# Router and shared feed-forward of the first layer: one loop body with routing a batch behind, against two unrolled streams with routing ahead

**Trace summary.** How to read it: one execution, slowest core, us unless ns; L and a number is a source line. 1 busy time by engine, 2 the same in 40 slices (tenths; PEclk the granted TensorE clock), 3 DMA queues, 4 the chain that set the end, 5 groups by cost and what they waited for, 6 DMA issues and landing times. The chain is left out here.

```text
span 2073.8 us, 26748 instructions
## 1 busy us (share of the span) xinstructions
PE 1621.7 (78%) x8992; PEld 1279.3 (62%) x8992; DVE 1276.2 (62%) x2584; ACT 884.3 (43%) x1533; POOL 632.6 (31%) x426
## 2 busy tenths in 40 slices
PE   5989897955999269999999635542399999999870
PEld 2434353513888268888888424432399999989870
DVE  4767676764675757777777489995234343343465
ACT  1675747561433135454444225432245343453320
POOL 4002020001144634333344456445211100111246
PEclk8989798986988679999999856765699999999985
DMA  8400000000011544444443411002213222122225
GB/s 293 178 1 2 1 0 0 1 1 30 1 41 41 188 137 152 150 138 140 139 148 117 148 54 54 28 34 72 93 37 91 75 92 75 41 85 75 77 71 165
DMA packets 116797, 169.27 MB, mean 82 GB/s; under 512 B 9960, under 2 KB 84584, under 8 KB 116592
## 3 DMA queue, kind: packets, MB, share of 16 engines
q1 hardware_dynamic: 104432, 134.75, 19.9%
q0 software_dynamic: 12288, 33.57, 5.0%
HBM read 106.10 MB, written 62.18 MB: 81 GB/s over the span
## 5 line engine op out<-in xcount | busy, mean ns | idle before, releaser
L2170 PE MATMUL ex_gp<-ex_hT,w_part 128*128 128x432 f32 x1152 | 249.4, 372 | 28.8 <-DVE ex_aT L2276 25.4
L2170 PEld LDWEIGHTS ex_gp<-ex_hT,w_part 128*128 128x128 f32 x1152 | 222.3, 196 | 44.4 <-DVE ex_aT L2276 31.3
L2199 PE MATMUL ex_yp<-ex_aT,w_part 128*128 128x432 f32 x1152 | 231.4, 360 | 0.0
L2228 ACT ACTIVATE ex_gp<-ex_gp 128x432 f32<-128x432 f32 x192 | 99.7, 519 | 297.8 <-PE ex_gp L2170 297.8
L2199 PEld LDWEIGHTS ex_yp<-ex_aT,w_part 128*128 128x128 f32 x1152 | 214.8, 188 | 8.7
L2276 DVE TENSOR_TENSOR ex_aT<-ex_gp,ex_aT 128x432 fp32r<-128x432 f32 x192 | 114.0, 606 | 134.9 <-ACT ex_aT L2232 134.9
L2136 POOL TENSOR_TENSOR w_part<-staging_all,w_part 128x2048 fp32r<-128x2048 f32 x14 | 63.8, 4580 | 377.4 <-ACT w_part L2224 377.4
L2031 DVE TENSOR_TENSOR ex_aT<-ex_a,ex_aT 128x512 fp32r<-128x512 f32 x92 | 160.2, 1741 | 2.3
L1969 PE MATMUL ex_dd<-ex_w_part,ex_aT 128*128 128x256 f32 x1104 | 143.5, 287 | 1.7
L1958 PE MATMUL ex_gp<-ex_hT,ex_w_part 128*128 128x512 f32 x552 | 142.1, 393 | 2.1 <-DVE ex_hT L2020 2.1
L1958 PE MATMUL ex_up<-ex_hT,ex_w_part 128*128 128x512 f32 x552 | 140.7, 391 | 0.0
(11 more groups left out here) (363 smaller groups left out, 3314.6 us busy)
## 6 DMA issues: line engine op xcount, KB each, us to landing
slots<-zero SPq DMA_DIRECT2D x70, 256.0 KB, 4.2
staging_all<-L_ffn_w SPq DMA_DIRECT2D x16, 1024.0 KB, 9.3
ex_rows<-slots SPq DMA_DIRECT2D x23, 512.0 KB, 4.0
y<-ex_ysb SPq DMA_DIRECT2D x23, 512.0 KB, 3.0
ex_rows<-slots SPq DMA_DIRECT2D x24, 432.0 KB
y<-ex_ysb SPq DMA_DIRECT2D x24, 432.0 KB
staging_all<-L_ffn_gate_w SPq DMA_DIRECT2D x12, 512.0 KB, 4.9
staging_all<-L_ffn_up_w SPq DMA_DIRECT2D x12, 512.0 KB, 5.9
```

What stands on the lines that cost most here:

```text
L2170: mm = pe.matmul(gp[f % NA][:, 0:BLK], w_part[s // NB1 % 2][:, pw, c:c + P], hT[:, ph, k, :], start=k == 0 and q == 0, stop=k == KD - 1 an ...
L2199: mm = pe.matmul(yp[j][:, 0:BLK], w[:, pw, c:c + P], aT[:, pa, k, :], start=k == 0 and q == 0, stop=k == FK - 1 and q == 2)
L2228: act.activation(gp[f % NA][:, 0:BLK], gp[f % NA][:, 0:BLK], ACT.Silu).then_inc(a_ready, 1)
```

**Old kernel.**

| | before |
|---|---|
| median of 3 runs | 2075.22 us |
| profiled execution, its own time | 2075.51 us |
| its span in the trace | 2073.8 us |
| TensorE busy (matmul) | 1621.7 us, 78% |
| VectorE busy | 1276.2 us, 62% |
| ScalarE busy | 884.3 us, 43% |
| GpSimd busy | 632.6 us, 31% |
| granted TensorE clock, mean share | 0.869 |

**Task.**

```python
h = _layernorm(x, axis=-1) * (1 + cb) + sb
x = x + gb * _L0_ffn_ref(h, ...)
# _L0_ffn_ref: 8 experts, TOP_K = 2, I = 512
shared = einsum(silu(einsum(x, shared_gate)) * einsum(x, shared_up), shared_down)
logits = einsum('bsh,eh->bse', x, router_w) + routing_bias
probs = sigmoid(logits)
scores, indices = top_k(probs, TOP_K)
scores = scores / sum(scores)
w = zeros((t, E_ROUTED)).at[arange(t)[:, None], idx].add(sc)
combined = einsum('tei,eih,te->th', silu(g) * u, down_w, w)
return shared + combined
```

**Modification.** The last batch's statistics and the norms leave the block before the stage; a block that only passes one semaphore stands in its place. The loop over batches is unrolled over the 8 groups. The routing of batch b now runs beside group 2b and its norm, its two router transposes and its scores beside group 2b - 1, so that the shared products get a transpose of their own. The routing's last part, which reads the rank counts from the two PSUM banks that the down projection uses next, stands behind the split of the next group's operand; the block table stands in the last group, and the first powers ahead of the first group. A token's normalised row is written once, in `hall`, and ScalarE's copy into it goes. The diff, cut:

```diff
--- before.py
+++ after.py
-        layer_stats(nc, env, 2, [BATCH - 1])
+        with nc.Block() as block:
+            @block.gpsimd
+            def _(pool):
+                pool.sem_inc(cleared, 1)
+            @block.sync
+            def _(sp):
+                sp.wait_ge(cleared, 1)
...
+        routing = {2 * b: b for b in range(BATCH)}
+        making = {2 * b - 1: b for b in range(1, BATCH)}
+        turns = [("router", 0), ("router", 1), ("shared", 0)]
+        fills = [("logits", 0), ("logits", 1)]
+        for i in range(NG):
+            if i in making:
+                turns += [("router", NGB * making[i]), ("router", NGB * making[i] + 1)]
+                fills += [("logits", NGB * making[i]), ("logits", NGB * making[i] + 1)]
+            if i in routing:
+                fills += [("ranks", 2 * routing[i]), ("ranks", 2 * routing[i] + 1)]
+            if i + 1 < NG:
+                turns += [("shared", i + 1)]
+            fills += [("out", UG * i + u) for u in range(UG)]
+        turn_of = {f: i for i, f in enumerate(turns)}
+        fill_of = {f: i for i, f in enumerate(fills)}
...
-            for b in range(BATCH):
-                if shared:
-                    add(b, 0)
-                if b > 0:
-                    send(b - 1)
-                if shared:
-                    add(b, 1)
-            send(BATCH - 1)
+            for i in range(NG):
+                if i - 1 in routing:
+                    send(routing[i - 1])
+                add(i)
             pool.wait_ge(sent, 16 * 2 * NT)
...
+            def turn(kind, g):
+                i = turn_of[kind, g]
+                if i > 0:
+                    k, q = turns[i - 1]
+                    pe.wait_ge(hT_done if k == "router" else hs_done, (q + 1) * KD)
                 for t in range(TPG):
-                    pe.wait_ge(h_ready, gi * TPG + t + 1 + 2)
-                    for j in range(KD):
-                        i = pe.transpose(tp[j][:, t * P:(t + 1) * P], h[:, t, j * P:(j + 1) * P], ident[:, :])
-                    i.then_inc(h_used, 1)
-            transposes(0)
-            def ranks(b, bank_of):
-                for q, m in enumerate((before, ones)):
-                    bk = bank_of()
+                    T = g * TPG + t
+                    if kind == "router":
+                        pe.wait_ge(h_ready, T + 1 + 2)
+                    for k in range(KD):
+                        mm = pe.transpose(tp[k][:, t * P:(t + 1) * P], hall[:, T, k * P:(k + 1) * P], ident[:, :])
+                mm.then_inc(turned, 1)
+            def bank_for(kind, q):
+                i = fill_of[kind, q]
+                if i >= 2:
+                    pe.wait_ge(dd_done, i - 1)
+                return dd[i % 2]
...
+            def project(i):
+                pair = [bank_for("out", UG * i + u) for u in range(UG)]
+                for k in range(FK):
+                    pe.wait_ge(a_done, i * FK + k + 1)
+                    for u in range(UG):
+                        for t in range(2):
+                            c = (2 * u + t) * P
+                            for q, (pa, pw) in enumerate(PASSES):
+                                mm = pe.matmul(pair[u][:, t * D:(t + 1) * D], aT[:, pa, k, c:c + P],
+                                               w_part[:, pw, WIN + k * D:WIN + (k + 1) * D],
+                                               start=t == 0 and k == 0 and q == 0, stop=k == FK - 1 and q == 2,
+                                               skip_group_check=True)
+                        if k == FK - 1:
+                            mm.then_inc(dd_ready, 1)
+            pe.wait_ge(env["rw_loaded"], 16 * 3)
+            turn("router", 0)
+            turn("router", 1)
+            turn("shared", 0)
+            scores(0)
+            scores(1)
+            pe.wait_ge(w_ready, 1)
+            for i in range(NG):
+                pe.wait_ge(hs_done, (i + 1) * KD)
+                g = NGB * making[i] if i in making else None
+                for f in range(FK):
+                    gate_up(i, f)
+                    if g is not None and f >= 2:
+                        turn("router", g + f - 2)
+                if g is not None:
+                    scores(g)
+                if i + 1 < NG:
+                    turn("shared", i + 1)
+                if g is not None:
+                    scores(g + 1)
+                if i in routing:
+                    ranks(routing[i])
+                project(i)
...
+            copy_hT(0)
+            copy_hT(1)
+            round_hs(0)
+            for i in range(NG):
+                g = NGB * making[i] if i in making else None
+                for f in range(FK):
+                    act.wait_ge(gu_ready, i * FK + f + 1)
+                    act.activation(silu[:, f % 2], gp[f % 2][:, :], ACT.Silu).then_inc(silu_ready, 1)
+                    if f > 0:
+                        round_a(i, f - 1)
+                    if f == 0 and i in routing:
+                        exponentials(routing[i])
+                    if g is not None and f >= 2:
+                        copy_hT(g + f - 2)
+                round_a(i, FK - 1)
+                if i + 1 < NG:
+                    round_hs(i + 1)
...
+            def norms(b):
+                tiles = slice(b * TPB, (b + 1) * TPB)
+                batch_norm(dve, env, tiles, norm, nn)
+            def last_stats():
+                for t in range(NT - TPB, NT):
+                    dve.bn_stats(row(env["stats"], t), row(x, t)).then_inc(stats3, 1)
+                dve.wait_ge(stats3, TPB)
...
+                def first():
+                    sigmoid()
+                    largest(0, m1, prob)
+                def middle_part():
+                    second()
+                    shares()
+                def last():
+                    ranks()
+                    slots_of(0, m1)
                     slots_of(1, m2)
-                    assert n(0) == ROUTE_STEPS[layer], n(0)
                     dve.sem_inc(routed, 1)
-                return (probabilities, normalise, lambda: largest(0, m1, prob), second, shares, ranks,
-                        lambda: slots_of(0, m1), finish)
-            def rest_of_hT(gi):
-                for j in range(KD):
-                    dve.wait_ge(hs_hi, gi * KD + j + 1)
-                    dve.tensor_tensor(hs[:, 1, j, :], tp[j][:, :], hs[:, 0, j, :].bitcast(F32), ALU.subtract
+                return shifted, first, middle_part, last
...
-            sweep(dve, body)
-            for piece in route(BATCH - 1):
-                piece()
-            if shared:
-                block_table(nc, dve, sb, env, order, base, count, ones, choice, sent_to, step,
-                            BATCH * ROUTE_STEPS[0] + 1, tabled)
-                dve.sem_inc(tabled, 1)
-                first_powers(dve, env)
-            else:
-                rest_of_set0(dve, env, layer)
+            dve.sem_inc(h_ready, 2)
+            norms(0)
+            make_h(0)
+            make_h(1)
+            first_powers(dve, env)
+            rest_of_hs(0)
+            take_logits(0)
+            take_logits(1)
+            for i in range(NG):
+                pieces = None
+                if i in routing:
+                    pieces = route(routing[i])
+                    pieces[0]()
+                if i in making:
+                    b = making[i]
+                    if b == BATCH - 1:
+                        last_stats()
+                    norms(b)
+                for f in range(FK):
+                    product(i, f)
+                    if f > 0:
+                        rest_of_a(i, f - 1)
+                    if pieces and 0 < f:
+                        pieces[f]() if f < 3 else None
+                    if i in making and f in (0, 1):
+                        make_h(NGB * making[i] + f)
+                    if i == NG - 1 and f == 1:
+                        block_table(nc, dve, sb, env, order, base, count, ones, choice, sent_to, step, n(0), tabled)
+                        dve.sem_inc(tabled, 1)
+                rest_of_a(i, FK - 1)
+                if i in making:
+                    take_logits(NGB * making[i])
+                if i + 1 < NG:
+                    rest_of_hs(i + 1)
+                if i in making:
+                    take_logits(NGB * making[i] + 1)
+                if pieces:
+                    pieces[3]()
+                gate_out(i)
```

More of the change, by code:

```diff
@@ L1284, in sweep @@
[L1284 to L1289, removed]
+        w_loaded, w_hi, w_ready, h_ready, xs_ready, turned, hT_done, hs_hi, hs_done = (
+            sem(k) for k in ("w_loaded", "w_hi", "w_ready", "h_ready", "xs_ready", "turned", "hT_done", "hs_hi", "hs_done"))
+        gu_ready, silu_ready, a_ready, a_hi, a_done, dd_ready, dd_done, x_done = (
+            sem(k) for k in ("gu_ready", "silu_ready", "a_ready", "a_hi", "a_done", "dd_ready", "dd_done", "x_done"))
@@ new lines, in router_and_shared @@
```

(142 more changed lines are left out.)

349 lines of the change are left out of this document (45 added, 304 removed).

**Forecast.** The stage was taken as bounded by TensorE and VectorE in its loop and GpSimd behind it. Tail 39 gained, front 7 and loop 25 lost, some 7 us net: 2068 us predicted, range 2050 to 2085.

**Effect.** New time over old: 1.0076, so slower.

The changed kernel is slower: 2092.85 us median of four runs (2088.75 to 2094.09), against 2076.27 us for the kernel before on the same chip; ratio 1.0076, 95% interval 1.0059 to 1.0094. The profiled execution took 2093.09 us, its span 2091.3 us.

The account below looks back on a forecast made before the run.

Parts of the forecast that it names:

- tail: After the last down projection: the last batch's sends start about 4 us after group 6, the stage ends some 32; 39 us gained.
- front: Before the first gate product: norm block goes, but first powers stand ahead; first product near 514 instead of 507.3, 7 us lost.
- loop: From first product to end of the last projection: 178.6 us before, about 203 us after, 25 lost.
- The routing groups: Four loop groups: projection's banks wait for rank reads behind about 14 us of VectorE work; 6 us idle, about 27 each.
- The groups that make rows: Loop groups carrying double scores and transposes; taken at about 24 us each.
- The strongest way to the other side: Each routing wait drops the clock for the whole projection, 9.6 us instead of 6.0; adds some 20 us, gives 2088 us.
- the slower side: Whole kernel: time slower by over 0.2%, chance 0.28.

**Why the prediction was wrong.**

The forecast was 2068 us, 7 to 8 us faster, out of a tail shorter by 39, a front longer by 7 and a loop longer by 25; the kernel took 2092.85, 17 us slower. In the profiled executions the parts that the change touches came out 10.0 us longer in place of some 7 shorter: 36.4 less in the tail, 7.4 more in the front, 39.0 more in the loop. Another 7.6 us lie in parts that it does not touch, 10.2 more in the middle stage and 2.6 less ahead of the change.

**The main cause.** The loop grew by 39.0 us, from 178.6 to 217.6, and gave back more than the 36.4 us that the tail saved. The largest piece of it is one wait: the routing's rank counts lie in the two PSUM banks (the memory that TensorE writes its products to) that the group's down projection fills next, and VectorE reads them only after the rest of its queue, so that TensorE stands idle for 5.08 us ahead of the projection in each of four groups (20.3 us) and then takes 7.4 to 8.4 us for 48 products that take 6.0 undisturbed. With the counts alone put into two gate and up banks, and VectorE's order of work untouched, the routing groups fell from 27 to 28 us to 20 to 21.5, 28.7 us in the four; the other groups gave 7 us of it back, the loop fell by 21.8 us to 195.8, and the time to 2064.60, 0.67% faster than the kernel before (ratio 0.9933, interval 0.9904 to 0.9962). So the change without this wait is a gain, and with it a loss. The forecast had this wait in its sum at about the right size; what it missed stands below.

**The tail: right.** It was foreseen that the stage would end some 32 us after group 6; it ended 32.5 us after it. The parts of the 32 us were off and cancelled: the sends started 2.9 us after group 6 in place of 4, and the next stage's first work came 9.1 us after the last send in place of 7, with GpSimd's add of the last group, 2.50 us, in between. The gain was 36.4 instead of 39 us because the last group, taken at 22 to 23 us, took 19.9.

**The front: right.** 7 us lost were foreseen, 7.4 were lost: the first powers, moved from behind the loop to ahead of the first group, kept VectorE until 510.6 us, and TensorE waited 7.42 us for its operand. Part of this is GpSimd's weight split: four one-column multiply-adds of the first powers took 6.37 us beside its 6.78, and four of the same operation on two columns 0.61 after it. The Trainium skill, page "SBUF — State Buffer", section "SBUF: two separate sides", says that VectorE and GpSimd share a port pair as "an exclusive lock, not a bandwidth split", which an instruction of VectorE with two SBUF inputs needs against a GpSimd one that reads SBUF; the trace agrees.

**The routing groups: right in size.** These are the four groups beside which a batch is routed. The wait for the rank reads was named, with 6 us of idle and 27 us a group; measured were 1.5 us of idle ahead of the counts and 5.1 ahead of the projection, and 26.8 to 28.1 us.

**The groups that make rows: the step that failed.** These are the three groups beside which the norm, the router's transposes and the scores of the next batch are computed. The sum took 24 us for each; they took 27.2, 29.9 and 31.0. That is 16 us for the three, and the loop's miss is 14 (39 instead of 25). 24 us is hardly more than the products at full speed: an undisturbed group of 19.6 us in the kernel before, two more sets of transposes at 0.8 us and a second set of scores at 1.8 make some 23 us, an estimate from that trace. Two things were left out.

The first is VectorE's order of work: it runs the nineteen dependent operations of the norms ahead of the group's first product of silu and up, and TensorE's third slice waits for that product. In the changed kernel this shows as 1.1 to 2.2 us a group, 4.5 in all, because VectorE gets ahead while TensorE waits in the routing group before (the norms of the second group begin 0.8 us after its first product, and 2.6 us after it without that wait); with that wait gone it was 3.1 to 3.7 us, and in two of the three groups the products behind it ran slow. With the norms of two batches computed up front as well, those two groups fell from 30 us to 26.2 and 25.1, while the third, left as it was, took 31.0, and the time went to 2055.60.

The second is the clock: the down projections of these groups took 7.4 to 8.4 us in place of 6.0, 6.0 us more in all, although TensorE had waited only 0.3 to 0.5 us, behind a stretch of transposes and eight-column score products. Over the slowest of them, 8.43 us long, the granted clock was 0.66 (615.9 to 624.1 us). The doubled transposes, which the 24 us include, account for 6 us over the three groups: with one transpose in place of two these took 26.8, 27.6 and 27.7 us.

**The strongest way to the other side: near in its number, in part by luck.** It was said that every routing wait might slow the whole projection, to 9.6 us, with a slow group start behind it, some 20 us in all, and give 2088 us. The projections behind the wait were slow, but took 7.4 to 8.4 us, the group behind each began at full speed, with six products in 1.55 us, and the routing groups came out as in the sum itself. That the measured 2092.85 lies near 2088 is luck in part: the time came from the groups that make rows and from the middle stage. The granted clock of the first routing group was 0.82 with the wait, a part of it at 1.2 and a part at 2.4 GHz, and 0.92 without; of the next, 0.87 with it and 1.00, all at 2.4 GHz, without. The Trainium skill, page "TensorE: Matmul & The Clock Gate", section "What's actually happening", has it that "the default state is throttled, and activity releases the throttle"; here 48 products took 7.36 us after 5.08 us of idle and 5.99 without it. The chance given to the slower side, 0.28, was too small because the sum had taken the groups that make rows nearly at full speed.

**The middle stage: not in the sum, and its cause is open.** Some 10 us of the profiled difference lie 400 us behind the change, in a stage that it does not touch: 335.3 and 335.1 us in two profiles, against 325.1 and 324.7 before. The instructions are the same, at a lower clock: over 50 us of the stage the granted clock was 0.73 before (1300 to 1350 us) and 0.55 after (1307.3 to 1357.3 us). The timeline of TensorE in the stage, before and after:

```profile
1278.35 2.33 PE L2526 MATMUL md_lg<-rw,md_spare 128*128 128x8 f32 x16
1280.54 0.63 PE L2502 MATMUL md_bk<-ident,md_spare 128*128 128x128 f32 x4
...
1281.45 1.89 PE L2513 MATMUL md_bk<-md_s,ident 128*128 128x256 f32 x8
```

```profile
1286.01 3.42 PE L2453 MATMUL md_lg<-rw,md_spare 128*128 128x8 f32 x16
1289.28 1.09 PE L2429 MATMUL md_bk<-ident,md_spare 128*128 128x128 f32 x4
...
1291.02 3.30 PE L2440 MATMUL md_bk<-md_s,ident 128*128 128x256 f32 x8
```

Sixteen eight-column products took 2.33 us before and 3.42 after, and the products behind them stayed slow for another 5 us. The stage took 328.8 us with 7.3 us of pure delay put into the kernel before. In the edited versions of the changed kernel it took 330.4 us with the rank counts in other banks, 324.5 with the norms of two batches ahead as well, and 327.1 with one transpose in place of two. Two profiles of each kernel agree within 0.4 us, so the difference was no accident of one execution; but it is not shown for every execution. Nine executions of the changed kernel took 2083.03 to 2098.00 us, at mean granted clocks of 0.872 to 0.860, and the two profiled ones, 2093.09 and 2098.00, are among the slowest three; how long the stage was in the faster ones is not known. The 324.5 us of a version that keeps the new order speaks against a price of that order as such. The 3.7 us that came with the delay are from one profile, of the slowest of ten executions, so that a shift in time is not shown as a cause either. Delays of other sizes were not tried.

**What to carry to other kernels.**

When a side computation borrows the PSUM banks of the main stream, its reader's place in the other engine's queue becomes a wait of TensorE: give it a bank whose next writer is far away, here worth 21.8 us of the loop, and 24 to 28 us between the medians. When work is gathered into some groups to free others, cost each kind of group by the order of the busiest helper engine's queue, up to the first result that TensorE waits for, and not by the added products. A gain of 36 us in the tail is real and still loses when the loop pays it back in waits of 1 to 5 us and slow products behind them.

**What the runs showed of the hardware that was not expected.**

A stage with the same instructions took 324.5 to 335.3 us in eight profiles of six programs, and within 0.4 us of itself when the same program was profiled again (325.1 and 324.7; 335.3 and 335.1), although the attention's last product ended at 480.6 and 485.1 us in the two profiled executions of the changed kernel. No execution from the fast end of either kernel's range was profiled, so this holds for these profiles and not for every execution. And a projection runs slow behind a stretch of transposes and score products, not only behind idle time: 48 products in 8.15 us, at a granted clock of 0.69 (674.5 to 682.5 us), after 0.33 us of wait and 12.5 us of gate and up products, transposes and scores in which TensorE was busy for 12.1:

```profile
674.55 8.15 PE L1387 MATMUL rs_dd<-dn_w_part,rs_aT 128*128 128x256 f32 x48 [0.33 <-DVE rs_logits L1506]
```
